# A scan kernel on one core: readout weighting, output projection, residual, third layer norm and router logits moved into the scan, four steps at a time

## Chip, cores and metric

One Trainium2 chip, one core of it. The metric is the device time of one execution in microseconds (us); smaller is better.

## What is computed

x is [64 batch, 32 steps, 128], the context [64, 257, 128]. Three blocks stand one behind another, each on a layer norm of x and added to x:

```python
x = x + xattn(layernorm(x), ctx, ctx)        # 16 heads over 257 keys
x = x + scan_block(layernorm(x))             # the recurrence below
x = x + moe(layernorm(x))                    # 8 experts, top 1
# scan_block, step t, per batch row and block n of 4 (state S is 32 x 32)
delta = v_t - S @ kn
S_upd = tanh(beta_t[:, None] * S + outer(delta, kn))
S_new = (1 - w) * S + w * S_upd
Sq = S_new @ q_t
out_t = sum_n sm[n] * Sq * (Sq * sigmoid(Sq))
# then y = out @ W_out.T; x = x + y
# moe: logits = layernorm(x) @ Wr; e = argmax(logits); p = max softmax
# out = p * (gelu(layernorm(x) @ W1[e] + b1[e]) @ W2[e] + b2[e])
```

What matters here: out_t of a step depends on the state of that step alone, no later step needs it, and a layer norm divides each token by its own positive number, which changes neither the argmax over the experts nor the order of the sum.

## The kernel before

Tokens are laid out as columns (t, b), 2048 of them, 64 for each scan step; x is kept transposed (128 features on the partitions). The five engines are programmed by hand and joined by semaphores; each engine runs its own list in order. In time the kernel has these stages: layer norm and cross attention (0 to 285 us in the profile), second layer norm and the features of all steps (285 to 317), the scan (317 to 652), a tail that turns the scan's readout into tokens sorted by expert (652 to 698), sixteen scatters of tokens to DRAM by expert (698 to 720), and 23 expert tiles (720 to 779).

The scan has 32 steps, each in two halves g = 0, 1 of 128 x 1024 state elements. One step, by engine:

- VectorE (step, L1108): state times key (L1080, `state_keys`), blend of the last step's half 1 into S (L1087), the next step's keys (L1068, reads two SBUF tiles), half 1 of L1080, then for each half the sum over the partial products (L1092, `delta`), outer product (L1097) and tanh's argument (L1106), and the blend of half 0.
- TensorE (step, L498): `retrieve(t, 0)` and `retrieve(t, 1)` (L478, L480) into bank 1 and bank 2, columns 0 to 127, then `readout(t - 2)` (L492), 16 fp32 matmuls into bank 3.
- ScalarE (step, L689): two scaled copies of S (L692), tanh of half 0 (L687), copies of the next step's beta and query (L681, L682, `beta_query`, which waits for GpSimd's query products of the step before), the copy of the readout (L675, `sq_out`), tanh of half 1.
- GpSimd (step, L859): beta times state for step t + 1 (L846, two ops), then query times state of step t (L855, two ops).

Every fp32 matmul is two MATMUL records and two weight loads in the profile, and x counts records. The loops of the scan on all four engines have a body of two steps (`Fori`), with two or four steps written out ahead and two behind.

The tail, all of it after the scan, works in four chunks of 512 tokens (8 steps). VectorE adds the two parts of the readout (L1139), squares it (L1145), multiplies by the router's softmax (L1150) and by the sigmoid that ScalarE makes (L714, L1157). TensorE sums the halves (L522), ScalarE copies (L720), TensorE projects (L530), VectorE adds to x (L1179). Then `layernorm(2)`: means by matmul (L311), subtraction (L895), squares (L611), variances (L316), square root (L618), reciprocal (L899), the reciprocal spread over 128 rows by matmul (L323), scaling (L903), router logits (L543). Then 16 transposes of the scaled tokens (L551), VectorE's argmax (L1185 to L1191), the two counting matmuls (L556, L557), behind them 16 transposes of x (L562), the copies of both sets into token rows (L738, L742), and VectorE's chain of small operations that gives each token its slot (L1200 to L1243). GpSimd scatters (L879) when slots and all token rows are there. SyncE loads all of w1 into S's place and all of w2 into xcn's place (L285, L288) before the expert tiles.

## Time and profile before

| | us |
|---|---|
| median of 3 runs | 781.98 |
| lowest, highest | 775.91, 782.33 |
| the profiled execution, its own time | 781.31 |
| span of that execution (first to last instruction) | 779.1 |
| mean granted TensorE clock | 0.946 |

Busy shares of the span: TensorE 82% in matmuls and 68% in weight loads, VectorE 76%, GpSimd 66%, ScalarE 53%. A granted clock of 1.00 is 2.4 GHz and 0.50 is 1.2 GHz. The time outside the span is 781.31 - 779.1 = 2.2 us.

### The profile page before, as it was taken

How to read it: one execution, taken by the hardware profiler on the slowest of the kernel's cores; microseconds unless marked ns; L12 is line 12 of the kernel's file. 1: busy time of each engine (PE TensorE's matmuls, PEld its weight loads, DVE VectorE, ACT ScalarE, POOL GpSimd, SP SyncE). 2: the span in 40 equal slices, each digit the busy share in tenths (PEclk: the TensorE clock that was granted, in tenths of full speed). 3: DMA queues.
4: the chain of work that ended last, by engine and by line, in shares of the span. 5: the costliest groups of instructions: out<-in, count | busy, mean ns of one | idle time of the engine just before them, and what ended most of it. 6: DMA issues, size and time to landing. Idle time of an engine off the chain costs nothing.

```text
span 779.1 us, 17128 instructions
## 1 busy us (share of the span) xinstructions
PE 640.3 (82%) x5661; PEld 531.0 (68%) x5661; DVE 595.1 (76%) x1003; ACT 411.7 (53%) x1038; POOL 517.2 (66%) x417
## 2 busy tenths in 40 slices
PE   6799999999999887377777778877777788950996
PEld 5467776777667654377777777777777778750896
DVE  2567776777677538889999999999999999540574
ACT  2477777777777531534455444445445543420564
POOL 1278778787787606377888888888888885016244
PEclk9899999999999989669999999999999999865799
DMA  8122333222233880000000000000000001132331
GB/s 172 36 49 52 55 56 51 51 54 58 51 51 53 151 96 1 0 1 1 1 0 0 0 0 0 0 0 0 0 0 0 0 0 40 70 118 98 94 96 46
DMA packets 44549, 31.18 MB, mean 40 GB/s; under 512 B 14400, under 2 KB 42624, under 8 KB 44144
## 3 DMA queue, kind: packets, MB, share of 16 engines
q1 hardware_dynamic: 43024, 27.29, 17.2%
q0 software_dynamic: 1504, 3.62, 1.3%
q8 instruction: 12, 0.20, 0.1%
q14 instruction: 9, 0.07, 0.0%
HBM read 22.70 MB, written 8.20 MB: 40 GB/s over the span
## 4 chain that ended last, share of the span: by engine, by line
PE 42%; DVE 37%; issue 13%; POOL 3%; DVEq 2%; DMA 1%; ACT 1%; POOLq 0%; SPq 0%; ACTq 0%
DVE P L1080 9%; DVE pair L1097 9%; DVE pair L1106 8%; PE bank L395 7%; PE pair L384 5%; PE bank L372 5%; PE bank L411 5%; PE bank L356 4%; PE bank L413 3%; DVE S L1087 3%; POOL sorted_dram L879 2%; DVE dlt L1092 2%; PE bank L478 1%; PE pair L316 1%; PE bank L311 1%
## 5 line engine op out<-in xcount | busy, mean ns | idle before, releaser
L478 PE MATMUL bank<-P,cst 128*128 128x128 f32 x1024 | 150.8, 294 | 83.4 <-DVE P L1080 83.4
L478 PEld LDWEIGHTS bank<-P,cst 128*128 128x128 f32 x1024 | 129.7, 199 | 95.3 <-DVE P L1080 95.3
L846 POOL TENSOR_TENSOR A<-S,now 128x1024 f32<-128x1024 f32 x64 | 122.3, 1912 | 70.1 <-DVE S L1087 45.0
L855 POOL TENSOR_TENSOR QP<-S,now 128x1024 f32<-128x1024 f32 x64 | 150.4, 2370 | 1.3 <-PE bank L492 0.7
L634 ACT ACTIVATE rowf<-pair,nmx 128x257 f32<-128x257 f32 x256 | 118.0, 474 | 24.8 <-DVE nmx L923 24.8
L783 POOL TENSOR_TENSOR rowf<-rowf,rinv 128x1028 f32<-128x1028 f32 x64 | 121.6, 1900 | 2.5 <-DVE rinv L939 2.5
L492 PE MATMUL bank<-QP,cst 128*128 128x128 f32 x1024 | 120.2, 273 | 2.0 <-POOL QP L855 1.4
L687 ACT ACTIVATE pair<-pair 128x1024 f32<-128x1024 f32 x64 | 64.5, 1008 | 104.2 <-DVE pair L1106 101.2
L923 DVE TENSOR_REDUCE nmx<-pair 128x2 f32<-128x514 f32 x128 | 82.7, 687 | 48.2 <-PE pair L384 48.2
L492 PEld LDWEIGHTS bank<-QP,cst 128*128 128x128 f32 x1024 | 117.3, 188 | 2.3 <-POOL QP L855 1.6
L1087 DVE SCALAR_TENSOR_TENSOR S<-pair,wown,SP 128x1024 f32<-128x1024 f32 x64 | 82.0, 1281 | 2.9 <-ACT pair L687 1.1
L692 ACT ACTIVATE SP<-S,omw 128x1024 f32<-128x1024 f32 x64 | 73.1, 1144 | 15.0 <-DVE S L1087 15.0
L1097 DVE TENSOR_TENSOR pair<-dlt,bank 128x1024 f32<-128x1024 f32 x64 | 78.7, 1229 | 2.2
L1106 DVE TENSOR_TENSOR pair<-pair,A 128x1024 f32<-128x1024 f32 x64 | 78.5, 1226 | 1.1
L1080 DVE TENSOR_TENSOR P<-S,bank 128x1024 f32<-128x1024 f32 x64 | 77.6, 1212 | 0.1
L395 PE MATMUL bank<-cst,rowf 128*128 128x128 f32 x512 | 67.5, 275 | 1.3 <-POOL rowf L783 1.1
L395 PEld LDWEIGHTS bank<-cst,rowf 128*128 128x128 f32 x512 | 58.8, 143 | 1.8 <-POOL rowf L783 1.3
L792 POOL TENSOR_TENSOR pv<-vlast,rowf 128x128 f32<-128x128 f32 x64 | 26.0, 406 | 50.2 <-PE bank L413 43.2
L634 ACT ACTIVATION_READ_ACCUMULATOR rowf<-pair,nmx 128x1 f32 x256 | 51.9, 203 | 0.0
L627 ACT ACTIVATE Ksb<-bank,cst 128x257 f32<-128x257 f32 x64 | 30.5, 476 | 38.4 <-PE bank L356 38.4
L372 PEld LDWEIGHTS bank<-cst,ctxr 128*128 128x128 f32 x256 | 33.9, 193 | 20.3 <-ACT Ksb L627 19.3
L384 PE MATMUL pair<-Ksb,qbd 32*128 32x257 f32 x512 | 46.3, 432 | 1.6 <-ACT Ksb L627 1.3
(171 smaller groups left out, 1036.6 us busy)
## 6 DMA issues: line engine op xcount, KB each, us to landing
ctxr<-in_ctxT_dram SPq DMA_DIRECT2D x64, 129.0 KB, 2.7
vlast<-sorted_dram SPq DMA_DIRECT2D x64, 64.0 KB, 3.0
sorted_in<-sorted_dram SPq DMA_DIRECT2D x23, 129.0 KB, 2.1
sorted_dram<-cst SPq DMA_DIRECT2D x2, 1472.0 KB, 15.3
S<-in_w_dram SPq DMA_DIRECT2D x1, 2048.0 KB, 8.0
xcn<-in_w_dram SPq DMA_DIRECT2D x1, 2048.0 KB, 7.7
out_dram<-cst SPq DMA_DIRECT2D x1, 1472.0 KB, 15.3
cst<-in_cst_dram SPq DMA_DIRECT2D x1, 1343.0 KB, 11.8
```

The costliest lines, as they stand in the source:

```text
L384: last = mm(bank[4 + g][:, 0:S_CTX], qbd[r, pos % 2, :, :], Ksb[r, pos % 2, :], start=True, stop=True)
L395: last = tr(bank[half][:, k * 128:(k + 1) * 128], P[:, pos % 4, 2 * half + g, c * KCH:(c + 1) * KCH], C("ident"))
L478: last = mm(part, C("minus"), P1[:, g, :, m:m + 4], start=(m == 0), stop=(m == N_ST - 4))
L492: last = mm(bank[3][:, 0:4 * N_ST], C("ident"), QP[:, pos % 2, :, :, m:m + 2].rearrange("p g i j -> p (g i) j"), start=(m == 0), stop=(m = ...
L634: last = af(P[:, pos % 4, g, :], bank[4 + g][:, 0:S_CTX], ACT.Exp, bias=nmx[:, pos % 2, g:g + 1], accum_out=rsum[:, pos % 2, g:g + 1])
L783: pool.tensor_tensor(P[:, pos % 4, :, :], P[:, pos % 4, :, :], rinv[:, pos % 2, :].unsqueeze(2).to_broadcast([128, NG, S_CTX]), ALU.mult). ...
L846: pool.tensor_tensor(A[:, g, :, :], S[:, pos % 2, g, :, :], now[:, pos % 2, g, :].unsqueeze(2).to_broadcast([128, N_ST, N_ST]), ALU.mult). ...
L855: pool.tensor_tensor(QP[:, pos % 2, g, :, :], S[:, (pos + 1) % 2, g, :, :], now[:, pos % 2, 2:3, :].to_broadcast([128, N_ST, N_ST]), ALU.m ...
L1080: v.tensor_tensor(P1[:, g, :, :], S[:, pos % 2, g, :, :], key_rows(pos, g), ALU.mult).then_inc(p1_ok, 1)
L1087: v.scalar_tensor_tensor(flat(S[:, (pos + 1) % 2, g, :, :]), pair[g][:, :, :].rearrange("p a f -> p (a f)"), wown[:, bass.ds(t, 1), g], fl ...
L1097: v.tensor_tensor(pair[g][:, :, :].rearrange("p a (i j) -> p (a i) j", j=N_ST), dlt[:, g, :].unsqueeze(2).to_broadcast([128, N_ST, N_ST]), ...
L1106: v.tensor_tensor(psg, psg, A[:, g, :, :], ALU.add).then_inc(arg_ok, 1)
```

## The change

All of what lies between the readout and the router logits is done for one group of four steps (a quad: 256 tokens) in a slot at the end of a step, on TensorE and ScalarE, with two multiplications on GpSimd. A quad q takes four slots in turn: at a step with t % 4 = 2 TensorE adds the two parts of the readout (two matmuls with the identity) and ScalarE makes sigmoid and square, GpSimd then multiplies by the softmax and by the sigmoid; at t % 4 = 0 TensorE sums the halves and ScalarE copies; at t % 4 = 1 TensorE adds x (identity) and the projection in one accumulation and ScalarE copies it to x; at t % 4 = 3 TensorE multiplies by `centre_w` (identity minus mean), ScalarE makes two copies of the centred tokens and their squares; and at the next t % 4 = 0 the logits and variances of the quad come as four matmuls of 8 and 1 columns each per 128 tokens (two of each). The slots use columns 128 and up of bank 2. The first slot is that of step 6, and there is none at step 7. The loop bodies of TensorE, ScalarE and GpSimd become four steps, with twelve steps written out ahead; VectorE's loop stays as it was. Seven quads' sums are begun inside the scan; the last two quads (a = 6, b = 7) are finished by a list of their own behind it, in which the readout of step 31 stands behind quad 6's projection on TensorE. The norm's scale 1/std is no longer spread and multiplied into the tokens: logits and rows are made from centred tokens, one square root and one reciprocal serve all of them, logits are scaled after the argmax, and rows are scaled when they are copied after their transposes. The second group of centred rows' transposes comes after the counting matmuls. The diff, cut to its core (the removed tail is described above):

```diff
-            sp.wait_ge(bo_ok, 1)
             sp.wait_ge(qp_ok, 2 * T)
+            sp.wait_ge(tanh_ok, 2 * T)
             sp.dma_start(w1all, w1_d).then_inc(w1_in, 16)
             sp.wait_ge(tx_mm, NC)
-            sp.wait_ge(r_mm, NC)
+            sp.wait_ge(r_mm, 1)
             sp.dma_start(w2all, w2_d).then_inc(w2_in, 16)
...
+            def quad_sum(q):
+                for k in range(2):
+                    last = mm(bank[2][:, QC], C("ident"), SQ2[:, k, bass.ds(QS * q, QS), :].rearrange("p t x -> p (t x)"),
+                              start=(k == 0), stop=(k == 1))
+                return last
+
+            def quad_halves(q, to):
+                pe.wait_ge(bo_ok, q + 1)
+                for k in range(QS):
+                    last = mm(to[0:G2 * N_ST, 128 + k * NB:128 + (k + 1) * NB],
+                              kq[:, k, :, :].rearrange("p g i -> p (g i)"), C("sum_halves"),
+                              start=True, stop=True)
+                return last
+
+            def quad_x(q, to):
+                mm(to[:, QC], C("ident"), x[:, bass.ds(QT * q, QT)], start=True, stop=False)
+
+            def quad_out(q, to):
+                return mm(to[:, QC], cst[0:G2 * N_ST, COL["wout"][0]:COL["wout"][1]], boT[:, :], start=False, stop=True)
+
+            def quad_centre(q, to):
+                return mm(to[:, QC], centre_w[:, :], x[:, bass.ds(QT * q, QT)], start=True, stop=True)
+
+            def quad_logits(to):
+                for k in range(2):
+                    at = cols(k, D)
+                    o = LG + k * (E + 1)
+                    mm(to[:, o:o + E], xcq[:, at], C("wr"), start=True, stop=True)
+                    last = mm(to[:, o + E:o + E + 1], xsq[:, at], C("mean")[:, 0:1], start=True, stop=True)
+                return last
+
+            def quad_slot(t, pos, i):
+
+
+                u = pos % QS
+                if pos < 6 or pos == 7:
+                    return
+                pe.wait_ge(dlt_ok, 2 * t + 2)
+                if u == 2:
+                    pe.wait_ge(sq_sb, t - 2)
+                    last = quad_sum(i - 1)
+                elif u == 3:
+                    last = quad_centre(i - 2, bank[2])
+                elif u == 0:
+                    if pos >= 12:
+                        quad_logits(bank[2])
+                    last = quad_halves(i - 2, bank[2])
+                else:
+                    quad_x(i - 2, bank[2])
+                    last = quad_out(i - 2, bank[2])
+                last.then_inc(slot_mm, 1)
...
+            def step(t, pos, i):
+                retrieve(t, 0)
+                if pos == 7:
+                    pe.wait_ge(slot_out, 1)
+                elif pos >= 8:
+                    pe.wait_ge(slot_out, t - 7)
+                retrieve(t, 1)
...
-
-            for t in range(4):
...
+
+            pe.wait_ge(centre_ok, 1)
+            for t in range(12):
+                step(t, t, t // QS)
+            with pe.Fori(3, NQ) as i:
+                for u in range(QS):
+                    step(QS * i + u, 12 + u, i)
+
+
+            a, b = NQ - 2, NQ - 1
+
+            for half in range(2):
+                readout(T - 2, T - 2, half)
+            pe.wait_ge(slot_out, T - 7)
+            quad_logits(bank[2])
+            quad_halves(a, bank[2]).then_inc(end_mm, 1)
+            pe.wait_ge(end_sb, 1)
+            quad_x(a, bank[2])
+            quad_out(a, bank[2]).then_inc(end_mm, 1)
+            for half in range(2):
+                readout(T - 1, T - 1, half)
+            pe.wait_ge(end_sb, 2)
+            quad_centre(a, bank[2]).then_inc(end_mm, 1)
+            pe.wait_ge(dlt_ok, 2 * T)
...
+            pe.wait_ge(sq_sb, T)
+            for k in range(2):
+                last = mm(bank[1][:, QC], C("ident"), SQ2[:, k, QS * b:T, :].rearrange("p t x -> p (t x)"),
+                          start=(k == 0), stop=(k == 1))
+            last.then_inc(end_mm, 1)
+            pe.wait_ge(st_ok, G2 * (T + 1))
+            quad_x(b, bank[6])
+            pe.wait_ge(end_sb, 3)
+            quad_logits(bank[2]).then_inc(end_mm, 1)
+            pe.wait_ge(end_sb, 4)
+            quad_halves(b, bank[1]).then_inc(end_mm, 1)
+            pe.wait_ge(end_sb, 6)
+            quad_out(b, bank[6]).then_inc(end_mm, 1)
+            pe.wait_ge(end_sb, 7)
+            quad_centre(b, bank[1]).then_inc(end_mm, 1)
+            pe.wait_ge(end_sb, 8)
+            quad_logits(bank[1]).then_inc(r_mm, 1)
+
+            def centred_rows(c):
                 if c >= 2:
                     pe.wait_ge(tx_sb, c - 1)
                 for k in range(4):
-                    last = tr(bank[2 + c % 2][:, k * D:(k + 1) * D], xn[:, cols(4 * c + k, D)], C("ident"))
+                    last = tr(bank[4 + c % 2][:, k * D:(k + 1) * D], xc[:, cols(4 * c + k, D)], C("ident"))
                 last.then_inc(tx_mm, 1)
 
+            centred_rows(0)
+            centred_rows(1)
             pe.wait_ge(best_ok, 1)
             best = eeq[:, :, :].rearrange("p t e -> p (t e)")
-            mm(bank[5][:, 0:TT * E], C("before"), best, start=True, stop=True)
-            mm(bank[5][:, TT * E:2 * TT * E], C("ones"), best, start=True, stop=True).then_inc(count_mm, 1)
+            mm(bank[3][:, 0:TT * E], C("before"), best, start=True, stop=True)
+            mm(bank[3][:, TT * E:2 * TT * E], C("ones"), best, start=True, stop=True).then_inc(count_mm, 1)
+            centred_rows(2)
+            centred_rows(3)
...
+            def sum_out(q, frm):
+                quad = bass.ds(QS * q, QS)
+                af(BT[:, quad, :, :].rearrange("p t g i -> p (t g i)"), frm[:, QC], ACT.Sigmoid)
+                return af(kq[:, :, :, :].rearrange("p t g i -> p (t g i)"), frm[:, QC], ACT.Square)
+
+            def halves_out(frm):
+                return nc.scalar.copy(boT[:, :], frm[0:G2 * N_ST, QC])
+
+            def logits_out(q, frm):
+                return nc.scalar.copy(lgv[:, bass.ds(2 * q, 2), :].rearrange("p k e -> p (k e)"), frm[:, LG:LG + 2 * (E + 1)])
+
+            def x2_out(q, frm):
+                return nc.scalar.copy(x[:, bass.ds(QT * q, QT)], frm[:, QC])
+
+            def centre_out(q, frm):
+                nc.scalar.copy(xc[:, bass.ds(QT * q, QT)], frm[:, QC])
+                nc.scalar.copy(xcq[:, :], frm[:, QC])
+                return af(xsq[:, :], frm[:, QC], ACT.Square)
+
+            def quad_slot(t, pos, i):
+                u = pos % QS
+                if pos < 6 or pos == 7:
+                    return
+                if pos == 6:
+                    act.wait_ge(slot_mm, 1)
+                else:
+                    act.wait_ge(slot_mm, t - 6)
+                if u == 2:
+                    sum_out(i - 1, bank[2]).then_inc(slot_out, 1)
+                elif u == 3:
+                    centre_out(i - 2, bank[2]).then_inc(slot_out, 1)
+                elif u == 0:
+                    if pos >= 12:
+                        logits_out(i - 3, bank[2])
+                    halves_out(bank[2]).then_inc(slot_out, 1)
+                else:
+                    x2_out(i - 2, bank[2]).then_inc(slot_out, 1)
...
+                quad_slot(t, pos, i)
...
+            for t in range(12):
+                step(t, t, t // QS)
+            with act.Fori(3, NQ - 1) as i:
+                for u in range(QS):
+                    step(QS * i + u, 12 + u, i)
...
+            a, b = NQ - 2, NQ - 1
             sq_out(T - 2, T - 2)
...
+            act.wait_ge(end_mm, 1)
+            logits_out(a - 1, bank[2])
+            halves_out(bank[2]).then_inc(end_sb, 1)
+            act.wait_ge(end_mm, 2)
+            x2_out(a, bank[2]).then_inc(end_sb, 1)
...
+            act.wait_ge(end_mm, 3)
+            centre_out(a, bank[2]).then_inc(end_sb, 1)
+            act.wait_ge(end_mm, 4)
+            sum_out(b, bank[1]).then_inc(end_sb, 1)
+            act.wait_ge(end_mm, 5)
+            logits_out(a, bank[2]).then_inc(end_sb, 1)
+            act.wait_ge(end_mm, 6)
+            halves_out(bank[1]).then_inc(end_sb, 1)
+            act.wait_ge(end_mm, 7)
+            x2_out(b, bank[6]).then_inc(end_sb, 1)
+            act.wait_ge(end_mm, 8)
+            centre_out(b, bank[1]).then_inc(end_sb, 1)
+            act.wait_ge(r_mm, 1)
+            logits_out(b, bank[1]).then_inc(end_sb, 1)
+            act.wait_ge(end_sb, 9)
+            af(std[:, :].unsqueeze(2), lgv[:, :, E:E + 1], ACT.Sqrt, bias=C("eps")).then_inc(std_ok, 1)
+            act.wait_ge(rt, 3)
             af(eexp[:, :, :], elog[:, :, :], ACT.Exp).then_inc(rt_exp, 1)
 
+            act.wait_ge(rstd_ok, 1)
             for c in range(NC):
                 act.wait_ge(tx_mm, c + 1)
-                nc.scalar.copy(tok_row[:, 4 * c:4 * c + 4, 0:D],
-                               bank[2 + c % 2][:, :].rearrange("p (k d) -> p k d", k=4)).then_inc(tx_sb, 1)
+                for k in range(4):
+                    last = af(tok_row[:, 4 * c + k, 0:D], bank[4 + c % 2][:, k * D:(k + 1) * D], ACT.Copy,
+                              scale=rstd[:, 4 * c + k:4 * c + k + 1])
+                last.then_inc(tx_sb, 1)
...
+            pool.tensor_tensor(centre_w[:, :], C("ident"), C("mean"), ALU.subtract).then_inc(centre_ok, 1)
...
+            def quad_weights(q, out):
+                quad = bass.ds(QS * q, QS)
+                pool.wait_ge(slot_out, out)
+                pool.tensor_tensor(kq[:, :, :, :].rearrange("p t g i -> p (t g) i"),
+                                   kq[:, :, :, :].rearrange("p t g i -> p (t g) i"),
+                                   smo[:, quad, :].rearrange("p t g -> p (t g)").unsqueeze(2).to_broadcast([128, QS * G2, N_ST]),
+                                   ALU.mult).then_inc(wsq_ok, 1)
+                pool.wait_ge(wsq_ok, q + 1)
+                pool.tensor_tensor(kq[:, :, :, :].rearrange("p t g i -> p (t g i)"),
+                                   kq[:, :, :, :].rearrange("p t g i -> p (t g i)"),
+                                   BT[:, quad, :, :].rearrange("p t g i -> p (t g i)"), ALU.mult).then_inc(bo_ok, 1)
...
+                if pos % QS == 2 and 6 <= pos < T - 2:
+                    quad_weights(i - 1, 1 if pos == 6 else QS * (i - 1))
...
+            with pool.Fori(3, NQ - 1) as i:
+                for u in range(QS):
+                    step(QS * i + u, 12 + u, i)
+            for t in range(T - QS, T):
+                step(t, t, t // QS)
+            quad_weights(NQ - 2, QS * (NQ - 2))
...
+            q = slice(T - QS, T)
+            dve.wait_ge(end_sb, 4)
+            v.tensor_tensor(kq[:, :, :, :].rearrange("p t g i -> p (t g) i"), kq[:, :, :, :].rearrange("p t g i -> p (t g) i"),
+                            smo[:, q, :].rearrange("p t g -> p (t g)").unsqueeze(2).to_broadcast([128, QS * G2, N_ST]),
+                            ALU.mult).then_inc(own_sq, 1)
+            dve.wait_ge(own_sq, 1)
+            dve.wait_ge(bo_ok, NQ - 1)
+            v.tensor_tensor(kq[:, :, :, :], kq[:, :, :, :], BT[:, q, :, :], ALU.mult).then_inc(bo_ok, 1)
+
+            dve.wait_ge(end_sb, 9)
+            lg = lgv[:, :, 0:E]
...
+            dve.wait_ge(std_ok, 1)
+            v.reciprocal(rstd[:, :], std[:, :]).then_inc(rstd_ok, 1)
+            dve.wait_ge(rstd_ok, 1)
+            v.tensor_tensor(elog[:, :, :], elog[:, :, :], rstd[:, :].unsqueeze(2).to_broadcast([128, TT, E]),
+                            ALU.mult).then_inc(rt, 1)
...
+            dve.wait_ge(rt_exp, 1)
+            link(v.tensor_reduce(esum[:, :], eexp[:, :, :], AX.X, ALU.add))
+            v.reciprocal(tok_row[:, :, 2 * D + 1:ROW], esum[:, :].unsqueeze(2)).then_inc(row_ok, 1)
```

## Rows read from the trace of the kernel before

**Rows 1.** Busy time by stretch: start:end, us, PE, PEld, DVE, ACT, POOL, clock, DMA, GB/s
```profile
317.00:652.00 335.00, 260.74 (x2129) 249.15 (x2130) 323.34 (x353) 157.71 (x222) 268.69 (x127) 0.97 0.00 0
652.00:698.00 46.00, 39.27 (x261) 33.04 (x259) 28.78 (x71) 16.18 (x29) 2.76 (x2) 0.85 0.25 92
678.00:690.00 12.00, 12.00 (x56) 11.64 (x57) 3.73 (x12) 3.50 (x6) 0.00 (x0) 0.50 0.00 0
```

**Rows 2.** Timeline of one step in the middle of the scan: start us, us, instruction
```profile
465.70 1.21 DVE L1080 TENSOR_TENSOR P<-S,bank 128x1024 f32<-128x1024 f32 x1
...
468.19 0.22 DVE L1068 TENSOR_TENSOR bank<-rowf,nrm 128x64 f32 x1
...
469.45 0.28 DVE L1092 TENSOR_REDUCE dlt<-bank 128x32 f32<-128x128 f32 x1
...
471.70 3.76 PE L492 MATMUL bank<-QP,cst 128*128 128x128 f32 x32
...
475.60 0.38 ACT L675 COPY xcn<-bank 128x128 f32 x1 [0.19 <-PE bank L492]
475.64 1.91 POOL L846 TENSOR_TENSOR A<-S,now 128x1024 f32<-128x1024 f32 x1 [0.72 <-ACT now L682]
475.95 1.21 DVE L1080 TENSOR_TENSOR P<-S,bank 128x1024 f32<-128x1024 f32 x1
476.08 1.01 ACT L687 ACTIVATE pair<-pair 128x1024 f32<-128x1024 f32 x1
...
477.22 0.49 PE L478 MATMUL bank<-P,cst 128*128 128x128 f32 x2 [1.76 <-DVE P L1080]
...
478.59 1.91 POOL L846 TENSOR_TENSOR A<-S,now 128x1024 f32<-128x1024 f32 x1 [1.04 <-DVE S L1087]
```

**Rows 3.** Timeline, the scan's second keys operation, beside a GpSimd operation
```profile
318.32 1.22 DVE L1068 TENSOR_TENSOR bank<-rowf,nrm 128x64 f32<-128x64 f32 x1
```

**Rows 4.** Timeline at the end of the scan: last blend, last query product, last readout
```profile
651.14 1.28 DVE L1087 SCALAR_TENSOR_TENSOR S<-pair,wown,SP 128x1024 f32<-128x1024 f32 x1 [1.07 <-ACT pair L687]
...
652.51 2.73 POOL L855 TENSOR_TENSOR QP<-S,now 128x1024 f32<-128x1024 f32 x1 [0.52 <-DVE S L1087]
...
655.29 3.86 PE L492 MATMUL bank<-QP,cst 128*128 128x128 f32 x32 [1.42 <-POOL QP L855]
```

**Rows 5.** Timeline of the tail: one of each kind of operation that the change uses
```profile
659.08 1.15 PE L522 MATMUL bank<-cst,KN 128*64 128x64 f32 x16
...
659.93 0.68 DVE L1157 TENSOR_TENSOR KN<-KN,BT 128x512 f32<-128x512 f32 x1
...
667.90 1.98 PE L311 MATMUL bank<-x,cst 128*128 128x512 f32 x4
...
671.30 1.28 ACT L618 ACT_TABLE_LOAD   x1
...
675.90 0.96 PE L543 MATMUL bank<-cst,xcn 128*128 128x8 f32 x8
...
687.64 0.57 ACT L738 COPY rowf<-bank 128x512 f32<-128x512 f32 x1
...
690.87 1.10 PE L562 MATMUL pair<-cst,x 128*128 128x128 f32 x8
```

**Rows 6.** Timeline of GpSimd ahead of the scan: a two-input operation of 512 columns
```profile
305.99 1.14 POOL L830 TENSOR_TENSOR BT<-rowf,cst 128x512 f32<-128x512 f32 x1
```

**Rows 7.** Timeline of the tail: last logits, argmax done, counts there, first scatter
```profile
683.11 3.42 PE L543 MATMUL bank<-cst,xcn 128*128 128x8 f32 x16
...
688.07 0.29 DVE L1191 TENSOR_TENSOR eeq<-eeq,efirst 128x128 f32<-128x128 f32 x1
...
691.12 0.29 DVE L1200 COPY tot<-pair 128x128 f32<-128x128 f32 x1 [2.19 <-PE pair L557]
...
697.97 1.16 POOL L879 DMA_INDIRECT sorted_dram<-rowf,slotu  x1 [42.73 <-DVE slotu L1243]
```

**Rows 8.** DMA queues from 318 to 388 us: instruction fetches, packets, MB, share
```profile
q8 instruction: 3, 0.05, 0.3%
```

148 lines of the change are left out of this document (24 added, 124 removed).

## The prediction

> **What bounds the kernel now.** I read the page first: no engine is above 82% over the whole span, so the bound has to be sought stage by stage. The busy times by stretch say that VectorE works 323.34 of the scan's 335 us, and in the 46 us of tail behind it 28.78, with TensorE at 39.27 but for 12 us of them at a granted clock of 0.50 [rows 1]. The timeline of one scan step comes next. The step repeats from 465.70 to 475.95, 10.25 us, with VectorE back to back, and the other engines each have a gap in it: TensorE 1.76 us between the readout and the next retrieve, GpSimd 0.72 and 1.04 us [rows 2]. The tail is a chain with TensorE in most links: last blend done at 651.14 + 1.28 = 652.42 [rows 4], last logits at 686.53, counts at 691.12, first scatter at 697.97 [rows 7]. So the kernel has 45.5 us between the last blend and the first scatter, in which nothing but small and half-overlapped work is done; behind it the scatters are paced by their issue and the expert tiles follow, and the change touches neither.
>
> **Inside the scan: what is added and what hides it.** VectorE gets nothing new, so the 10.25 us stay unless one of the others makes it wait.
>
> TensorE's slot stands between the readout's end (471.70 + 3.76 = 475.46) and the retrieve at 477.22 [rows 2]. A 512-column fp32 matmul takes 1.98 / 2 = 0.99 us, four logit matmuls 0.96, eight of 64 columns 1.15 [rows 5]. The slots therefore take, for 256 columns at half of 0.99: sum 2 x 0.5 = 1.0; centre 0.5; x and projection 1.0; logits and halves 0.96 + 0.58 = 1.54. All are under 1.76, and half 0's delta on VectorE comes only at 469.45, as soon as the product of half 1 is through, so a little more would be absorbed. Cost taken: 0. If the cover were gone, each overrun shifts the retrieve, then both deltas, one to one.
>
> ScalarE's slot is queued behind tanh of half 1, which ends at 476.08 + 1.01 = 477.09, when the slot's matmuls are done. Its copies are worked out from 0.57 us for 512 columns [rows 5] and 0.38 for the readout's 128 [rows 2]: about 0.44 for 256. The longest slot (centre, three operations) is 1.3 us. Behind it wait the two scaled copies of S and the next tanh, which comes a step's length (10.25) after the last, so they have room; and TensorE's wait for the slot ahead of `retrieve(t, 1)` comes about 2.6 us after 477.22, when the slot (ended by 478.5) is over. Cost 0.
>
> GpSimd is the tight one. An operation of 512 columns takes 1.14 us there [rows 6]; half of the columns is between 0.57 and 0.8 (a fixed part stays), I take 0.65, so the two multiplications take 1.4 us with their wait, once in four steps, six times inside the scan. Its own wait costs nothing: ScalarE's output came 6 us before. The gaps it falls into are 0.72 + 1.04 = 1.76 us, of which the first has to be overrun: beta times state starts at about 476.4 in place of 475.64 and ends at 478.3, just ahead of VectorE's keys, which run at 468.19 in the step shown, so at 478.43 in this one, and of the second one's start at 478.59 [rows 2]. That the keys can be held there is in the trace: beside a GpSimd operation they took 1.22 us where they take 0.22 otherwise [rows 3, 2]. The Trainium skill (SBUF — State Buffer) says why it may: a VectorE operation with two inputs in SBUF and a GpSimd one that reads SBUF share a port pair, and the second waits for the whole of the first. Bounds: 0, and at 0.8 us per multiplication 0.3 us for the keys plus 0.3 for what they hold, six times, 4 us. It is nearer to the first; I take 1 us in all.
>
> ScalarE needs no table load for the slots: sigmoid, tanh, copy and square ran in the old tail and scan without one, and only square root (1.28, [rows 5]) and exp had theirs.
>
> **Behind the scan: the new chain,** from the last blend at 652.42.
>
> 1. GpSimd's last query product, 2.4 us (it took 2.73 beside VectorE's additions [rows 4], which are gone), and quad 6's two multiplications, 1.4: 656.4.
> 2. On TensorE the last readout is now queued behind quad 6. Halves 0.58, copy 0.4, x and projection 1.0, three handovers of 0.1: 658.6. The last readout took 3.86 and ended at 659.15 [rows 4]; now it ends at 662.5. Here the change loses 3.3 us.
> 3. Quad 7, each with a handover of about 0.1: copy of the readout 0.4, sum 1.0, sigmoid and square 0.9 (behind quad 6's centred copies, ending at 664.3), two multiplications on VectorE at 0.42 (512 columns take 0.68 [rows 5]), halves 0.6, copy 0.4, projection 0.5, copy 0.4, centre 0.5, three copies 1.3, logits 1.0, copy 0.3: some 9.2 us with the handovers, 671.7 at full clock.
> 4. The clock. It fell to 0.50 in the old tail for 12 us in which matmuls of 1 and 8 columns were most of the work [rows 1]: eight logit matmuls then took 3.42 us where four took 0.96 before [rows 7, 5]. The new quad 7 leaves TensorE idle for more than half of the time, so I expect the fall from about 667: projection, centre and logits cost 0.5 + 0.5 + 0.8 more. Logits are out at 673.4.
> 5. Argmax: from the last logits' end (686.53) to its result took 1.8 us [rows 7]: 675.2. Ahead of the counting matmuls stand only two groups of transposes, 1.1 us each at full clock [rows 5] and 1.7 at half, not all four as before: counts at 677.4, against 691.12.
> 6. VectorE's chain from counts to the slot took 691.12 to about 697.0; it gets the softmax sum and reciprocal inside it (0.6): 683.9. The reciprocal of std and the scaling of the logits (0.5 us) stand ahead of the counts and are hidden by them; the square root's table load of 1.28 is hidden by the argmax.
> 7. The rows become the longer way. ScalarE must load the square root's table (1.28), take the root (0.3), load exp's (1.28) and take it (0.3), from 673.4 to 676.5, and then takes each group of centred rows as four scaled copies of 128 columns (1.14 in place of 0.57): four times 1.14 with handovers gives 681.3, then come four groups of x with 0.57 each behind their transposes of 1.1, two banks in turn: 685.1.
> 8. GpSimd starts 0.9 us after its release as it did before (697.0 to 697.97): 686.0, against 697.97. Gain 12.0.
>
> SyncE's queue: w1 waits for the last query product and the last tanh and starts at 655 rather than behind the first chunk's product; w2 waits for the centred transposes and starts at about 680, lands some 8 us later and overlaps the first scatters. First use is 20 us later, so neither moves the end. What follows the first scatter moves forward as a whole.
>
> Sum: 781.31 - 12.0 + 1.0 = 770.3 us. The profiled execution lies 0.7 us below the median of 781.98, inside the three runs' spread, so 770.3 stands for the median too. A measurement of this kernel can tell about 1% (7.8 us) from no change.
>
> **Rivals.**
>
> A. GpSimd's two multiplications are slower than 0.65 us and the beta product is pushed into the keys and beyond; through the query product, for which ScalarE waits ahead of the readout's copy and tanh, it reaches the blend (tanh of half 1 starts 0.04 us after the argument, so there is no slack). 0.5 to 1.2 us per quad, 3 to 7 in all: 773 to 777. For it: 1.76 us of gap against 1.4 of work. Against: it occurs in one step of four.
>
> B. The tail is at half clock through all its transposes. Then 16 transposes' excess over step 7, about 4 us: 774. For it: the old tail kept the low clock even while TensorE was loaded with small matmuls; against: after the 16 transposes of full width it rose, the next eight records took 1.10 [rows 5].
>
> C, the one that ends slower: instruction fetch at the loops' turn. TensorE's body grows from two to four steps. The scan ran 2129 matmul records in 32 steps and as many loads [rows 1], 133 a step; a body of four steps with its slots is near 600 instructions. The trace shows fetches of 16 KB only in the first steps of the scan, three of them up to 388 us [rows 8], and the step at 465 has no gap at a loop's turn: the two-step body, 270 instructions, is kept. If 600 are not, each of the five turns has to fetch before TensorE goes on. With a piece at 1 us or more and two to three pieces in a row, that is 2.5 to 3 us a turn, 13 to 15 us: 783 to 785. It decides from 2.4 us a turn, where the 12 us are gone. Against it: nothing in this trace shows a body dropped. The Trainium skill (Runtime: NRT & Kernel Launch, Instruction fetch mechanics) says that a taken branch to outside the current two pages stalls for a fetch, and that TensorE's buffer holds 2048 instructions, the others' 512; by that buffer size the new body still fits.
>
> **Chances.** The forecast (a gain of 8 to 15) 0.68; A 0.12; B 0.10; C 0.05; a milder gain lost between A and C 0.05. Faster by over 1% (below 774.2): the forecast but for a little, half of B, a quarter of A, 0.76. Within 1%: 0.17. Slower: C and what is unnamed, 0.07. The range runs from 765 (full clock throughout, which gives step 4's 1.8 and step 5's 1.2 back, and no loss in the scan, 15 gained, with some spread between runs) to 778 (A at its worst).
>
> **What would show it.** Cadence: the state-key product 10.25 us apart in all steps; at t % 4 = 2 (and the next) within 0.3. The retrieve after a slot starts right behind the product. The last readout starts near 658.6 - 652.4 = 6.2 us after the last blend and not 2.9. From last blend to first scatter 33.6 us in place of 45.5. Clock 0.50 somewhere between projection and counts. First scatter released by ScalarE's rows, not by the slot. Fetches at each fourth step would be C; keys of over 0.3 us would be A. A gain under 7 or a cadence above 10.5 would make me wrong.

## The result and the profile after

The changed kernel takes 768.45 us (median of 4 runs, 766.50 to 769.41) beside 780.53 for the kernel before in the same comparison: a ratio of 0.9866 with a 95% interval of 0.9822 to 0.9911, 1.3% faster. Timed once more, beside two other kernels, it gave 0.9872 (0.9833 to 0.9912).

The kernel before does not have one time: of its 45 executions in the later comparisons 17 took 772.5 to 776.3 us at a mean granted clock of 0.953 to 0.960, and 28 took 778.3 to 783.5 us at 0.939 to 0.951. The execution whose rows are shown (781.31 us, 0.946) is of the second kind. The changed kernel's ten took 766.5 to 769.4 us, all at 0.939 to 0.946. So its gain is about 12 us over the one group (median 780.5) and about 7 over the other (775.3).

The profiled execution took 769.41 us, its span is 767.6 against 779.1.

Where the 11.5 us of span went is read from three marks in both traces: the first state-key product, the end of the last blend, and the first scatter.

| stretch | before | after | difference |
|---|---|---|---|
| start to the scan's first product | 317.18 | 315.27 | -1.9 |
| scan, to the last blend's end | 335.24 | 337.44 | +2.2 |
| last blend to first scatter | 45.55 | 34.37 | -11.2 |
| first scatter to end | 81.13 | 80.52 | -0.6 |

The first two rows of the table almost cancel and neither is the change's work (below). The busy times by stretch of the changed kernel (columns as in [rows 1]):

```profile
317.50:652.70 335.20, 285.48 (x2282) 267.97 (x2283) 321.76 (x350) 166.71 (x268) 274.55 (x139) 0.97 0.00 1
652.70:687.00 34.30, 26.48 (x138) 21.48 (x136) 8.83 (x43) 14.77 (x41) 3.65 (x3) 0.70 0.27 98
657.00:664.00 7.00, 6.48 (x27) 5.04 (x26) 0.00 (x0) 0.81 (x3) 0.00 (x0) 0.53 0.63 264
664.00:671.00 7.00, 5.88 (x42) 4.87 (x40) 0.85 (x2) 2.52 (x8) 0.00 (x0) 0.98 0.02 4
671.00:685.00 14.00, 10.99 (x45) 8.75 (x45) 7.62 (x39) 9.98 (x27) 0.00 (x0) 0.51 0.13 35
```

The tail is 34.3 us with VectorE at 8.83, where it was 28.78 of 46 us [rows 1]; its additions, squares and weightings are gone. TensorE's clock was granted at 1.00 only between 664 and 671; from 657.4 to 664.2 and from 671.1 to 684.7 it was 0.50.

The timeline of that tail, for [rows 4, 7]:

```profile
651.43 1.28 DVE L1217 SCALAR_TENSOR_TENSOR S<-pair,wown,SP 128x1024 f32<-128x1024 f32 x1 [1.08 <-ACT pair L756]
...
655.80 0.72 POOL L982 TENSOR_TENSOR kq<-kq,BT 128x256 f32<-128x256 f32 x1
...
656.58 0.68 PE L503 MATMUL bank<-cst,kq 128*64 128x64 f32 x8 [1.64 <-POOL kq L982]
...
657.79 1.22 PE L509 MATMUL bank<-x,cst 128*128 128x256 f32 x2 [0.52 <-ACT boT L764]
...
658.93 1.22 PE L512 MATMUL bank<-boT,cst 64*128 64x256 f32 x2
...
660.08 5.81 PE L553 MATMUL bank<-QP,cst 128*128 128x128 f32 x32
...
671.58 1.22 PE L515 MATMUL bank<-x,centre_w 128*128 128x256 f32 x2 [0.46 <-ACT x L770]
...
675.73 0.17 ACT L767 COPY lgv<-bank 128x18 f32<-128x18 f32 x1 [1.96 <-PE bank L522]
...
677.43 0.29 DVE L1281 TENSOR_TENSOR eeq<-eeq,efirst 128x128 f32<-128x128 f32 x1
...
679.03 0.29 DVE L1292 COPY tot<-bank 128x128 f32<-128x128 f32 x1 [0.75 <-PE bank L624]
...
681.39 2.18 ACT L851 ACTIVATE rowf<-pair,rstd 128x128 f32<-128x128 f32 x8 [0.17 <-PE pair L616]
...
682.18 3.29 PE L631 MATMUL pair<-cst,x 128*128 128x128 f32 x16
...
685.08 1.07 ACT L856 COPY rowf<-pair 128x512 f32<-128x512 f32 x2 [0.36 <-PE pair L631]
685.20 0.17 DVE L1338 CAST slotu<-slot 128x16 uint32<-128x16 f32 x1
687.08 1.16 POOL L1009 DMA_INDIRECT sorted_dram<-rowf,slotu  x1 [30.55 <-ACT rowf L856]
```

The lines show the new order: quad 6's second multiplication on GpSimd (L982), its halves (L503) after 1.64 us in which TensorE had nothing, then x and projection (L509, L512), and only then the last readout (L553), which took 5.81 us, not the 3.86 of [rows 4], as it ran at the low clock. Counts (L1292) stand at 679.03, slots (L1338) at 685.37, and the first scatter was released by ScalarE's last copy (L856, done at 686.15) and not by the slots.

A step inside the scan in which GpSimd has its two multiplications, for [rows 2]:

```profile
526.32 0.61 POOL L977 TENSOR_TENSOR kq<-kq,smo 128x256 f32<-128x256 f32 x1
...
527.11 0.73 POOL L982 TENSOR_TENSOR kq<-kq,BT 128x256 f32<-128x256 f32 x1 [0.18 <-POOL kq L977]
527.40 1.21 DVE L1210 TENSOR_TENSOR P<-S,bank 128x1024 f32<-128x1024 f32 x1
...
527.79 1.92 POOL L961 TENSOR_TENSOR A<-S,now 128x1024 f32<-128x1024 f32 x1
...
529.89 0.23 DVE L1198 TENSOR_TENSOR bank<-rowf,nrm 128x64 f32 x1
...
530.05 1.92 POOL L961 TENSOR_TENSOR A<-S,now 128x1024 f32<-128x1024 f32 x1 [0.34 <-DVE S L1217]
```

L977 and L982 took 0.61 and 0.73 us; the beta product (L961) starts at 527.79, 0.39 us behind the product (L1210) where it used to start 0.31 us ahead of it [rows 2], so 0.70 us later in the step, and ends at 529.71. The keys (L1198) come at 529.89 and the next beta product at 530.05, still with 0.34 us idle ahead of it. From product to product (L1210) the step takes 10.25 us, as before.

### The profile page after: what moved, and what is told of

The parts are those of the page before. It is cut to its first block, busy times and chain, and to the rows that moved or that the text cites. A ratio compares the mean times of both kernels' runs of the same rounds, so it can differ in the third digit from the quotient of the medians.

```text
span 767.6 us, 17071 instructions
## 1 busy us (share of the span) xinstructions
PE 648.8 (85%) x5693; PEld 535.5 (70%) x5693; DVE 576.3 (75%) x975; ACT 421.7 (55%) x1099; POOL 526.7 (69%) x432
## 4 chain that ended last, share of the span: by engine, by line
PE 42%; DVE 35%; issue 13%; POOL 4%; ACT 2%; DVEq 2%; DMA 1%; POOLq 0%; SPq 0%; ACTq 0%
DVE P L1210 9%; DVE pair L1227 8%; DVE pair L1236 7%; PE bank L404 7%; PE pair L393 5%; PE bank L381 5%; PE bank L420 5%; PE bank L365 4%; PE bank L422 3%; PE bank L487 3%; DVE S L1217 3%; POOL sorted_dram L1009 2%; DVE dlt L1222 2%; DVEq L1346 1%; PE bank L553 1%
## 5 line engine op out<-in xcount | busy, mean ns | idle before, releaser
L487 PE MATMUL bank<-P,cst 128*128 128x128 f32 x1024 | 153.3, 298 | 60.9 <-DVE P L1210 60.9
L487 PEld LDWEIGHTS bank<-P,cst 128*128 128x128 f32 x1024 | 132.4, 202 | 75.9 <-DVE P L1210 61.2
L961 POOL TENSOR_TENSOR A<-S,now 128x1024 f32<-128x1024 f32 x64 | 122.4, 1914 | 63.7 <-DVE S L1217 45.1
L553 PE MATMUL bank<-QP,cst 128*128 128x128 f32 x1024 | 122.2, 276 | 0.1
L553 PEld LDWEIGHTS bank<-QP,cst 128*128 128x128 f32 x1024 | 119.3, 191 | 1.2 <-issue 1.2
L1210 DVE TENSOR_TENSOR P<-S,bank 128x1024 f32<-128x1024 f32 x64 | 77.6, 1213 | 0.1
L696 ACT ACTIVATE Ksb<-bank,cst 128x257 f32<-128x257 f32 x64 | 30.6, 477 | 37.5 <-PE bank L365 37.5
L381 PEld LDWEIGHTS bank<-cst,ctxr 128*128 128x128 f32 x256 | 33.4, 190 | 20.0 <-ACT Ksb L696 18.7
```

The costliest lines, as they stand in the source:

```text
L487: last = mm(part, C("minus"), P1[:, g, :, m:m + 4], start=(m == 0), stop=(m == N_ST - 4))
L553: last = mm(bank[3][:, 0:4 * N_ST], C("ident"), QP[:, pos % 2, :, :, m:m + 2].rearrange("p g i j -> p (g i) j"), start=(m == 0), stop=(m = ...
L961: pool.tensor_tensor(A[:, g, :, :], S[:, pos % 2, g, :, :], now[:, pos % 2, g, :].unsqueeze(2).to_broadcast([128, N_ST, N_ST]), ALU.mult). ...
L1210: v.tensor_tensor(P1[:, g, :, :], S[:, pos % 2, g, :, :], key_rows(pos, g), ALU.mult).then_inc(p1_ok, 1)
```

## The experiments

The stretches are given for each profile from the last blend's end to the first scatter, "the tail": 45.55 us before, 34.37 in the changed kernel.

### The loops alone

On the kernel before, for TensorE (ScalarE and GpSimd likewise):

```diff
-            for t in range(4):
+            for t in range(12):
                 step(t, t)
-            with pe.Fori(2, T // 2) as i:
-                for u in range(2):
-                    step(2 * i + u, 4 + u)
+            with pe.Fori(3, T // 4) as i:
+                for u in range(4):
+                    step(4 * i + u, 12 + u)
```

> The kernel before with nothing changed but the loops: on TensorE, ScalarE and GpSimd twelve steps written out and a body of four steps. If longer bodies cost nothing: same time as before within 0.3% (the cadence 10.25 us in every pass). If they had to be fetched again at each turn: 2 us or more at every fourth step from step 12 on, 10 us in all, and the changed kernel would be hiding such a loss.

Ratio 0.9992 (0.9952 to 1.0032): the same. Every step from the fifth on takes 10.23 to 10.26 us, but for the last with 10.20, and so do the turns. Twelve written-out steps bring more instruction fetches: on the queue of [rows 8] six of 16 KB between 318 and 440 us, where the kernel before has three, then two more of 16 KB and two of 8 KB on another queue up to 476 us, and none from there to the end of the scan. None of them delays a step. Rival C is dead in this kernel.

This profile shows something besides. Here stand lines from the end of its tail in the timeline, and the busy times of its tail and of four microseconds in it (columns as in [rows 1]):

```profile
687.14 0.29 DVE L1200 COPY tot<-pair 128x128 f32<-128x128 f32 x1 [2.19 <-PE pair L557]
...
694.00 1.16 POOL L879 DMA_INDIRECT sorted_dram<-rowf,slotu  x1 [38.58 <-DVE slotu L1243]
```

```profile
652.60:694.00 41.40, 34.17 (x258) 27.97 (x256) 28.40 (x71) 16.09 (x29) 2.73 (x1) 0.96 0.27 102
684.00:688.00 4.00, 3.72 (x20) 3.72 (x20) 1.67 (x10) 2.02 (x5) 0.00 (x0) 0.57 0.22 49
```

Its tail has the operations of the kernel before and took 41.39 us (694.00 - 652.61) in place of 45.55: the clock was low only from 684.2 to 687.6, not for more than 13 us (677.3 to 691.0) as in the profile before. This execution took 775.71 us at 0.953 and so belongs to the quicker of the two groups. So 4 us of a tail can be the clock's doing, with no change of its operations, and single stretches of single profiles have to be compared with that in mind.

### The norm's scale later, nothing else

On the kernel before, its chunks kept after the scan; no spread and no scaled tokens, variances and logits together from centred tokens, one square root, rows scaled at the copy, two groups of transposes behind the counts:

```diff
-            layernorm(2, lambda c: (x2_ok, c + 1), router)
+            for c in range(NC):
+                pe.wait_ge(ln_sq, 2 * NC + c + 1)
+                for k in range(4 * c, 4 * c + 4):
+                    mm(bank[4][:, k:k + 1], xn[:, cols(k, D)], C("mean")[:, 0:1], start=True, stop=True)
+                    last = mm(bank[0][:, k * E:(k + 1) * E], xc[:, cols(k, D)], C("wr"), start=True, stop=True)
+                last.then_inc(r_mm, 1)
```

> The kernel before, with all of the readout's weighting, projection and norm after the scan in its old chunks, but with the norm's scale applied later as in the change (no spread, no scaled tokens, one square root, one reciprocal, rows scaled at the copy, two groups of transposes behind the counts). My account (both parts of the change shorten the same chain): the counts come 5 to 7 us earlier than before and the first scatter 4 to 7 us, 774 to 777 us; the rest of the changed kernel's gain belongs to the slots in the scan. Rival (the slots in the scan bring all of it): no more than 2 us.

Lines of the timeline of this kernel's tail:

```profile
673.61 0.36 PE L544 MATMUL pair<-cst,xcn 128*128 128x1 f32 x2
673.83 0.58 PE L545 MATMUL bank<-cst,xcn 128*128 128x8 f32 x2
...
682.37 0.57 PE L545 MATMUL bank<-cst,xcn 128*128 128x8 f32 x2
...
686.08 0.29 DVE L1223 COPY tot<-pair 128x128 f32<-128x128 f32 x1 [0.74 <-PE pair L567]
...
693.49 1.16 POOL L898 DMA_INDIRECT sorted_dram<-rowf,slotu  x1 [38.23 <-ACT rowf L761]
```

Ratio 0.9954 (0.9911 to 0.9998). In the profile the counts come at 686.08 - 652.44 = 33.6 us after the last blend, where it was 38.7, and the tail is 41.05, 4.5 less than before. Against the 45.55 us of the profile before, 4.5 of the 11.2 us would go with the late scale and 6.7 with the slots in the scan. Against the 41.39 us of the loops alone, whose tail has the same operations as before, the late scale brings 0.3. The median, 773.82, is 4.5 us below the 778.28 of the kernel before and 1.8 below the 775.57 of the loops alone in the same comparison. So the late scale is worth something between nothing and 4.5 us, and the expected 4 to 7 is not shown. The clock is in the fence: the small matmuls' pairs of records took 0.36 to 0.37 us up to 673.8 and 0.56 to 0.58 from then to 682.8, when the granted clock was 0.50 (673.8 to 690.9). TensorE had not been idle before that fall; it had worked without a gap from 665 on, and from 671.5 on with matmuls of 1 and 8 columns.

### Twice the work on GpSimd

In the changed kernel, two more multiplications into a tile that nothing reads:

```diff
+                for z in range(2):
+                    pool.tensor_tensor(kq2[:, z, :, :, :]...,
+                                       BT[:, 0:QS, :, :]..., smo[:, 0:QS, :]..., ALU.mult)
                 pool.wait_ge(wsq_ok, q + 1)
```

> The changed kernel with two more multiplications of 128 x 256 on GpSimd in each quad's turn, into a tile that nobody reads. My account (they fill a gap of 1.76 us, of which 1.4 are used): the additional 1.4 us overrun the gap by about 1.0, hold VectorE's keys and push the query products, and the six quads inside the scan and the one behind it cost 1 to 1.5 us each, 7 to 10 us in all. Rival (GpSimd is well off the path and its delay is absorbed by later slack): under 2 us, of them 1.4 behind the scan.

The timeline of this kernel in a step with the four multiplications, GpSimd and VectorE:

```profile
528.23 1.18 POOL L983 TENSOR_TENSOR kq<-BT,smo 128x256 f32<-128x256 f32 x2
...
529.38 0.72 POOL L988 TENSOR_TENSOR kq<-kq,BT 128x256 f32<-128x256 f32 x1
...
530.06 3.79 POOL L962 TENSOR_TENSOR A<-S,now 128x1024 f32<-128x1024 f32 x2
...
531.23 0.83 DVE L1204 TENSOR_TENSOR bank<-rowf,nrm 128x64 f32 x1
531.98 1.21 DVE L1216 TENSOR_TENSOR P<-S,bank 128x1024 f32<-128x1024 f32 x1
```

All six quads inside the scan make their step 10.86 to 10.89 us instead of 10.25: 0.63 each, 3.8 in the scan; the tail is 36.59, 2.2 more. The fence shows how: the beta product starts at 530.06, so the keys (L1204), which have two inputs in SBUF, take 0.83 us in place of 0.22 and the product of half 1 starts right behind them at 531.98. The keys' additional 0.61 us is all but 0.02 of what the step lost, so nothing of note came through the query products. That is rival A's mechanism, inside the 0.5 to 1.2 us a quad that the prediction gave it, though below the 1 to 1.5 expected for this kernel. The median is 775.01 us against 768.45 and 768.72 for the changed kernel in its own comparisons, 6.3 to 6.6 more, and the profiles give 6.0, part of it perhaps the clock's, whose first low stretch in this tail lasted 10.2 us (659.8 to 670.0) and not 6.8. The ratio of 0.9977 (0.9943 to 1.0012) would give about 8 us, but the kernel before had many of its quicker executions in that comparison. My figure of 7 to 10 was too high.

### Longer slots on TensorE

```diff
             pe.wait_ge(dlt_ok, 2 * t + 2)
+            for z in range(2):
+                mm(bank[2][:, QC], C("ident"), cst[:, COL["wq"][0]:COL["wq"][0] + QT], start=True, stop=True)
```

> The changed kernel with two more matmuls of 256 columns (1.0 us) ahead of the real ones in each of the 25 slots; their output is overwritten. The idle left ahead of the retrieve after a slot was 0.71 (x and projection), 0.90 (sum), 1.33 (centre) and 0.37 us (logits and halves). My account (a slot costs nothing until it overruns the idle time and a little more): the first three slots lose 0 to 0.3 us each, the logits' slot 0.4 to 0.6, some 3 us over the scan; no other place changes. Rival (slots already cost something through the order of the queues): 1.0 us in every slot, 25 us.

Ratio 0.9827 (0.9809 to 0.9844), not distinguishable from the changed kernel's. In the loop only the step behind a logits' slot got longer, 10.51 against 10.25, five times: 1.3 us. The other three kinds of slot took a whole microsecond more at no cost. The threshold model held, and its price was less than the 3 us I gave. The tail was 30.55 us here, with the same operations in it as the changed kernel's 34.37: its first low stretch was missing, and the clock stayed at 1.00 until 672.6, 17.0 us after the last blend. TensorE's idle time ahead of quad 6's halves was 1.15 us here and 1.64 in the changed kernel, as the longer last slot had moved the readout of step 30 back.

### All rows ahead of the counts

```diff
             centred_rows(1)
+            centred_rows(2)
+            centred_rows(3)
             pe.wait_ge(best_ok, 1)
```

> The changed kernel with all four groups of transposes of centred rows ahead of the counting matmuls, as the kernel before had them. My account (the counts start VectorE's chain of 6.2 us, so what stands ahead of them delays the slots): the last two groups wait for ScalarE's scaled copies, so the counts come at about 684 in place of 679, the slots at 690 and the first scatter 4 to 5 us later, released by the slots and no more by the rows. Rival (the rows' way is the longer one, so the counts have room): under 1.5 us.

The counts and the first scatter in this kernel's timeline:

```profile
682.81 0.29 DVE L1292 COPY tot<-bank 128x128 f32<-128x128 f32 x1 [4.99 <-PE bank L626]
...
690.11 1.16 POOL L1009 DMA_INDIRECT sorted_dram<-rowf,slotu  x1 [34.11 <-DVE slotu L1338]
```

Counts 30.6 us after the last blend (26.3 in the changed kernel), tail 37.92, 3.6 more where 4 to 5 were expected, and the first scatter released by the slots. The low clock lay within 0.5 us of the same places after the last blend as in the changed kernel, so this comparison of profiles is clear of it. The ratio of 0.9875 (0.9860 to 0.9890) does not tell the kernel from the changed one; the median of 771.23 us is 2.5 to 2.8 above the changed kernel's, in other comparisons. By the profiles the order of the transposes is worth 3.6 us with the late scale in place, since otherwise the counts wait for ScalarE's scaled copies (VectorE waited 4.99 us for the counting matmul, L626).

### Spare matmuls in the tail

Nine matmuls of 256 columns that nothing reads (18 records in the profile; the expectation says ten), in places where TensorE idled; for instance:

```diff
             quad_logits(bank[2])
+            pe.wait_ge(st_ok, G2 * (T + 1))
+            for _ in range(3):
+                mm(bank[4][:, 0:QT], C("ident"), cst[:, COL["wq"][0]:COL["wq"][0] + QT], start=True, stop=True)
             quad_halves(a, bank[2]).then_inc(end_mm, 1)
```

> The changed kernel with ten spare matmuls of 256 columns, whose output nobody reads, in TensorE's idle moments behind the scan; nothing else. It measures what the clock costs there. If the low clock came because TensorE idled, it stays at 1.00 until the counts: the last readout takes 3.8 in place of 5.8 us, x and projection 1.2 in place of 2.4, centre and logits half, in all 4 to 6 us off from the last blend to the counts. Rival (the clock doesn't answer to such matmuls, or their overruns cost what they bring): within 1 us of the changed kernel.

Lines of the timeline of this kernel's tail:

```profile
652.66 1.54 PE L583 MATMUL pair<-cst 128*128 128x256 f32 x6
...
656.89 3.86 PE L553 MATMUL bank<-QP,cst 128*128 128x128 f32 x32
...
666.50 0.69 PE L515 MATMUL bank<-x,centre_w 128*128 128x256 f32 x2
...
672.14 0.29 DVE L1303 COPY tot<-bank 128x128 f32<-128x128 f32 x1 [0.28 <-PE bank L635]
...
680.83 1.16 POOL L1020 DMA_INDIRECT sorted_dram<-rowf,slotu  x1 [26.45 <-ACT rowf L867]
```

The granted clock stayed at 1.00 from the scan to 671.9. The readout took 3.86 in place of 5.81 us and the last centring 0.69 in place of 1.22. Counts 21.6 us after the last blend, not 26.3 (4.7 less), tail 30.27 (4.1 less); ratio 0.9799 (0.9784 to 0.9814). Its executions took 763.27 to 765.54 us, all of them below all of the changed kernel's (766.50 to 769.41). Work that nobody needs made the kernel faster, so in this tail the low clock went when TensorE's idle times were filled with matmuls of 256 columns. That idleness alone brings the low clock is not shown: in the kernel with the late scale only, it fell behind a row of small matmuls with no gap in it.

### The last readout first

```diff
             quad_logits(bank[2])
+            for half in range(2):
+                readout(T - 1, T - 1, half)
             quad_halves(a, bank[2]).then_inc(end_mm, 1)
...
             quad_out(a, bank[2]).then_inc(end_mm, 1)
-            for half in range(2):
-                readout(T - 1, T - 1, half)
```

with ScalarE's `sq_out(T - 1)` and quad 7's sum moved up likewise, and quad 6's centring and its copies put behind that sum.

> The changed kernel with the readout of step 31 put ahead of quad 6's halves on TensorE (and its copy ahead on ScalarE), so that quad 7's sum no longer stands behind quad 6's projection. My account of the tail (the last readout is late because it is queued behind quad 6, and came at the low clock on top of it): the readout starts about 2.5 us after the last blend and takes 3.8 us, quad 7 begins some 6 us sooner, and the first scatter comes 4 to 6 us earlier than in the changed kernel, 763 to 765 us. Rival (the chain is bound by the row of small steps on ScalarE and TensorE for two quads, whatever their order): under 2 us. Both: the scan's cadence stays 10.25 us.

> The kernel of e1_last_readout_first, unaltered, timed beside the changed kernel. If putting the last readout first is worth the 4.9 us that the two profiles show: 0.6% below the changed kernel. If those were the clock's doing alone: the same within 0.2%.

> The changed kernel, unaltered, beside e9 and e11 on one chip. If its gain is 11 to 12 us as measured: a ratio of 0.984 to 0.987 to the kernel before. The tail of the kernel before differed by 4 us between two profiled executions with the same operations in it (45.5 and 41.4), by where the low clock fell, so one run's stretch can be off by that much.

Lines of the tail's timeline in the first of the three:

```profile
652.24 3.85 PE L553 MATMUL bank<-QP,cst 128*128 128x128 f32 x32 [0.25 <-POOL QP L969]
...
671.40 0.29 DVE L1291 COPY tot<-bank 128x128 f32<-128x128 f32 x1 [0.75 <-PE bank L623]
...
677.56 0.17 DVE L1337 CAST slotu<-slot 128x16 uint32<-128x16 f32 x1
679.21 1.16 POOL L1008 DMA_INDIRECT sorted_dram<-rowf,slotu  x1 [25.64 <-ACT rowf L855]
```

Tail 29.47 (679.21 - 649.74) and, in a second profiled execution, 29.48, against 34.37 and 34.26 for the changed kernel. In its first comparison it took 763.20 us (ratio 0.9850, 0.9776 to 0.9924). Timed side by side, 764.80 us (761.92 to 767.17; ratio 0.9830, 0.9789 to 0.9871) against 768.72 (767.81 to 768.87; 0.9872): 3.9 us less, 0.5% where 0.6 was expected, and no run of the one reaches into the range of the other. The readout came as the account said: it starts at 652.24 at full clock (3.85 us for its 32 records), 2.5 us after the last blend, the counts (L1291) start 21.7 us after it, not 26.3, and the scatter is released by the last copy (L855), the slots (L1337) having been done 0.6 us before. This doesn't separate the order from the clock, since TensorE is not left idle ahead of the readout any more; with the order left alone the spare matmuls gained 4.1 of the same 4.9 us, so most of it can be had by the clock alone. The profile with the longer slots has the old order at nearly this clock (1.00 until 17.0 us after the last blend there, until 16.1 here): its tail is 30.55, so the order by itself is worth about 1.1 us in these two profiles.

### Transposes in the gaps, twice

First the centred rows' transposes and one group of x in the gaps of the last quads' chain, copied by ScalarE as before:

> The kernel of e1_last_readout_first with 12 of the transposes (two groups of centred rows, one of x) moved into TensorE's idle moments of the last two quads' chain, two to four at a time. My account: they shorten the rows' way (which releases the first scatter) by what stood behind the logits, and they keep TensorE from idling, so that the clock may stay at 1.00; first scatter 2 to 5 us earlier than in e1, 27 to 24 us after the last blend. Rival (each handful delays the next link by its overrun, and the rows are bound by ScalarE's scaled copies): within 1 us of e1.

Tail 30.63 us, 1.2 more than with the last readout first and not 2 to 5 less; 764.72 us, ratio 0.9802 (0.9786 to 0.9818), nothing that can be told from it. The clock fell at 666.0 all the same and stayed low for the rest, and ScalarE's scaled copies could not start sooner, as they wait for the exp table and 1/std. Then three groups of x, copied by VectorE:

> The kernel of e1_last_readout_first with the transposes of the first three groups of x in TensorE's idle moments of the last quads' chain, and their copies on VectorE, which is idle there, not on ScalarE behind the scaled rows; one spare matmul. In e1 the first scatter was released by ScalarE's rows, 1.5 us behind the slots. My account (the rows' way on ScalarE, two table loads, 16 scaled copies and four copies of x, was the last to end): it gets some 2.5 us shorter, the slots become the last, and the first scatter comes 1 to 2.5 us earlier than in e1, about 27.5 us after the last blend. Rival (the transposes in the gaps delay the links by what they bring, as those of e7 did): within 0.5 us of e1.

The timeline of this kernel's tail, with VectorE's copy of a group of x rows, ScalarE's last copy, the slots and the scatter:

```profile
669.05 0.69 DVE L1294 COPY rowf<-pair 128x512 f32<-128x512 f32 x1 [2.20 <-PE pair L590]
...
679.23 0.60 ACT L874 COPY rowf<-pair 128x512 f32<-128x512 f32 x1
...
680.99 0.17 DVE L1361 CAST slotu<-slot 128x16 uint32<-128x16 f32 x1
682.13 1.16 POOL L1028 DMA_INDIRECT sorted_dram<-rowf,slotu  x1 [25.66 <-DVE slotu L1361]
```

The way of the rows on ScalarE did end sooner (679.83) and the slots (L1361, done 681.16) became the last, as I said; but the tail is 29.48, the same to 0.01 us, and the time 764.50 (ratio 0.9813, 0.9772 to 0.9853). The transposes delayed nothing: quad 7's centring started 14.7 us after the last blend in both. But the low clock set in at 667.1, 14.5 us after the last blend and not 16.1, and that centring took 1.22 us in place of 0.70, so the counts came 22.2 us after the last blend and not 21.7, which gave back the half microsecond by which the rows had been late. Of 1 to 2.5 us expected there was nothing: I had read a release by the rows as a distance of 1.5 us, and it was 0.6.

No version beat the last readout first clearly; it is faster than both kernels.

## Why the prediction came out as it did

The forecast was 770.3 us, a gain of 11; measured 768.45, a gain of 12.1 against the 780.53 of the same comparison. The steps, in us from the end of the last blend:

| step | forecast | measured |
|---|---|---|
| 1, quad 6 weighted | 4.0 | 3.8 |
| 2, x and projection of quad 6 done | 6.2 | 7.4 |
| 2, last readout done | 10.1 | 13.2 |
| 4, quad 7's logits copied | 21.0 | 23.2 |
| 5, argmax done | 22.8 | 25.0 |
| 5, counts | 25.0 | 26.3 |
| 6, slots | 31.5 | 32.7 |
| 7, rows | 32.7 | 33.4 |
| 8, first scatter | 33.6 | 34.4 |

The mechanism was right in its order: the slots fall into the idle times, the last readout is late behind quad 6, the rows release the scatter. The step that failed is the fourth, the clock. The forecast let it fall once, from about 667. It fell at 657.4, right behind the wait for GpSimd that step 1 had put there (TensorE had nothing from 654.9 to 656.6), rose at 664.2 and fell again at 671.1. The readout therefore cost 5.8 us and not 3.9. x and projection took 1.2 each at the low clock, where the sum had 0.5 each and they take 0.7 at full clock, so that term was also a little too small. The readout ended 3.1 us later than forecast. Two terms on the way to the scatter that were sized too high made up for most of it: from the readout's end to the copied logits 10.0 us, where the sum had 10.9, and from there to the last row 10.2, where it had 11.7, above all as ScalarE's four copies of x took 2.7 us and not 3.8. On the way to the slots the stretch from argmax to counts was 1.3 us, where the sum had 2.2, as more of the transposes ran beside the argmax.

That the total came within 2 us is luck in part. The tail gave 11.2 us and not 12.0, GpSimd cost 0.1 and not 1.0, and these two misses cancel; the other stretches (-1.9, +2.2, -0.6) nearly cancel too. And the sum started from an execution of the slower group of the kernel before. Against the median of the quicker group the gain is about 7 us, and below 7 the prediction would have called itself wrong.

In the scan I had put 1.0 us for GpSimd. Its true cost is 0.1: the steps with the multiplications take 10.24 to 10.26 us, but for one of 10.34. The two microseconds by which the scan is longer in this profile come from the first steps and from one of 11.54 us, and that is the clock again, low from 363.9 to 367.3 (the timeline of the changed kernel in that step, and last the same operation in a step at full clock):

```profile
363.79 3.66 PE L487 MATMUL bank<-P,cst 128*128 128x128 f32 x16
...
367.10 0.29 DVE L1222 TENSOR_REDUCE dlt<-bank 128x32 f32<-128x128 f32 x1 [1.20 <-PE bank L487]
...
529.13 1.81 PE L487 MATMUL bank<-P,cst 128*128 128x128 f32 x14
```

Sixteen records of a retrieve took 3.66 us, where fourteen take 1.81, and VectorE waited 1.20 us for them (L1222). Of the nine other profiles of kernels with the change six have no such step and three have it, all with the same work up to that step, as the first slot is that of step 6. The start of the scan at 315.27 and not 317.18 is no gain of the change either: kernels with the changed code have it at 313.95 to 317.10.

Rival A exists and lies 0.2 us away: the beta product ends at 529.71 and the keys start at 529.89. More work on GpSimd cost what the experiment above shows. The keys, a VectorE operation with two inputs in SBUF, took 0.83 us there and 0.23 clear of GpSimd. By the rule of the Trainium skill (SBUF — State Buffer, SBUF: two separate sides) the keys wait for the whole of the GpSimd operation on the port pair that the two engines share; the trace agrees, as they end at 532.06 and the first of the two beta products, of 1.9 us each, at about 531.95.

Rival B's condition came about and its price did not: the clock was low from 671.1 to 684.7, through all but the last of the transposes (the 16 of x, L631, took 3.29 us). But from 679.06 on ScalarE's copies were the slower, and waited for TensorE only 0.17 and 0.36 us (L851, L856), where the rival had put 4 us. Rival C did not occur: the turns of the four-step body cost nothing, and the last instruction fetch inside the scan is at 481.6. By the buffer of 2048 instructions that the Trainium skill names for TensorE (Runtime: NRT & Kernel Launch, Instruction fetch mechanics) the body fits, and the trace agrees; by its sentence on branches outside the current two pages, a body of near 600 instructions would have stalled at each turn; no turn in this trace does, and the measurement decides.

Open: how the gain divides between the slots and the late scale: the slots were not run without it, and it brought 0.3 or 4.5 us according to which profile of the old tail it is held against. Open too is why the clock is low in some executions of the same work and not in others.

## What to carry to other kernels

Work that no later step of a scan needs can be put into the idle times of the engines that do not bound it, and here it was free up to a threshold that the timeline of one step gives: the idle time ahead of the next dependent operation, for each engine by itself. Behind the scan, ask of each in-order queue what the last piece of the critical chain stands behind; here moving one readout ahead gave 3.9 us more, most of it, by the profiles, through the clock. Where a tail of small matmuls follows, count the clock as a term with its place, look for waits that leave TensorE idle and for rows of very small matmuls, and take more than one profile of the kernel before.

## What was not expected

Nine matmuls that nobody reads took 4.1 us off the tail (34.37 to 30.27), and the same operations in the tail of the kernel before took 45.55 us in one profiled execution and 41.39 in another. A whole microsecond added to a slot on TensorE cost nothing that can be seen in the step's length in three of the four kinds of slot, and 0.26 us in the fourth.
